# Norms and routing in other slots of the attention steps, another order of its blocks, and no products on zeros in front

**Profiler page.** One profiled execution on the slowest core, in us unless ns is written; L12 is line 12 of the kernel. 1 busy time (PEld: TensorE's weight loads), 2 busy tenths in 40 slices (PEclk: granted clock), 3 DMA queues, 4 the chain that ended last, 5 costly groups with the idle time before them and its releaser, 6 DMA issues.

```text
span 1050.6 us, 16762 instructions
## 1 busy us (share of the span) xinstructions
PE 986.3 (94%) x6248; PEld 877.2 (83%) x6248; DVE 620.9 (59%) x1718; ACT 424.6 (40%) x1076; POOL 175.3 (17%) x140
## 2 busy tenths in 40 slices
PE   4879999999999999999988799999999999999996
PEld 3769889999989999998876587888888888888875
DVE  7578675556555556555644645465555555555566
ACT  3584554433433333535454354342342233233223
POOL 4031113211132112312111300030020021012000
PEclk9799999999999999999999899999999999999999
DMA  7010001100013000000000030113124123213112
GB/s 260 21 51 12 1 2 43 40 1 2 1 53 106 1 2 1 2 1 2 1 1 2 1 117 22 42 62 115 61 64 141 60 60 136 67 61 136 62 49 91
DMA packets 25069, 51.19 MB, mean 49 GB/s; under 512 B 4195, under 2 KB 6629, under 8 KB 24229
## 3 DMA queue, kind: packets, MB, share of 16 engines
q1 hardware_dynamic: 24996, 50.24, 14.5%
HBM read 48.00 MB, written 2.23 MB: 48 GB/s over the span
## 4 chain that ended last, share of the span: by engine, by line
PE 81%; DVE 10%; ACT 7%; issue 2%; DMA 0%; SPq 0%; DVEq 0%; ACTq 0%
PE bank L339 67%; PE bank L400 5%; PE bank L523 4%; PE bank L407 2%; ACT prob L718 1%; ACT xn L659 1%; ACT L653 1%; DVE raw L1264 1%; DVE stats L1020 1%; DVE hh_lo L1268 1%; DVE raw L1256 1%; ACT hh_hi L853 1%; PE bank L370 1%; ACT x L659 1%; PE bank L351 1%
## 5 line engine op out<-in xcount | busy, mean ns | idle before, releaser
L718 ACT ACTIVATE prob<-prob,nbias 128x128 f32<-128x128 f32 x256 | 99.7, 391 | 191.4 <-DVE nbias L1122 191.4
L339 PE MATMUL bank<-hT_hi,wm_hi 128*128 128x512 f32 x400 | 159.8, 400 | 2.9 <-ACT raw L839 2.9
L339 PE MATMUL bank<-hT_hi,wm_lo 128*128 128x512 f32 x400 | 159.2, 398 | 0.0
L339 PE MATMUL bank<-hT_lo,wm_hi 128*128 128x512 f32 x400 | 158.4, 396 | 0.0
L853 ACT ACTIVATE hh_hi<-raw 128x512 fp32r<-128x512 f32 x88 | 55.6, 631 | 209.4 <-DVE raw L1264 209.4
L919 POOL TENSOR_TENSOR prob<-prob,rinv 128x512 f32<-128x512 f32 x64 | 66.6, 1040 | 408.0 <-DVE rinv L1133 408.0
L1256 DVE TENSOR_TENSOR raw<-bank,raw 128x512 f32<-128x512 f32 x100 | 69.0, 690 | 95.1 <-PE bank L339 83.3
L339 PE MATMUL bank<-hT_hi,w_qk_hi 128*128 128x512 f32 x256 | 114.3, 447 | 3.8 <-issue 3.5
L339 PE MATMUL bank<-wm_hi,hh_hi 128*128 128x256 f32 x400 | 113.6, 284 | 3.3 <-DVE hh_lo L1268 3.3
L339 PE MATMUL bank<-wm_hi,hh_lo 128*128 128x256 f32 x400 | 113.1, 283 | 0.0
L339 PE MATMUL bank<-wm_lo,hh_hi 128*128 128x256 f32 x400 | 113.0, 282 | 0.0
(11 more groups left out here) (146 smaller groups left out, 2212.6 us busy)
## 6 DMA issues: line engine op xcount, KB each, us to landing
raw_m<-in_w_moe SPq DMA_DIRECT2D x6, 1920.0 KB, 8.3
weight<-cw_rows SPq DMA_DIRECT2D x80, 128.0 KB, 2.9
raw<-in_w_att SPq DMA_DIRECT2D x32, 256.0 KB, 3.1
weight<-cw_rows SPq DMA_DIRECT2D x16, 224.0 KB, 2.9
weight<-cw_rows SPq DMA_DIRECT2D x16, 192.0 KB, 2.8
weight<-cw_rows SPq DMA_DIRECT2D x16, 160.0 KB, 2.6
x<-in_xT SPq DMA_DIRECT2D x4, 512.0 KB, 5.8
ctx_sb<-in_ctxT SPq DMA_DIRECT2D x4, 512.0 KB, 9.0
```

What stands on the lines that cost most here:

```text
L339: mm = nc.tensor.matmul(out_ap, stat(a), mov(b), start=first and n == 0, stop=last and n == total - 1, **kw)
L718: ins = nc.scalar.activation(prob[:, b, :], prob[:, b, :], ACT.Exp, bias=nbias[:, b:b + 1], scale=SCALE, accum_out=rowsum[:, b:b + 1])
```

**Timings so far.**

- profiled execution: 1052.36 us
- its span: 1050.6 us
- TensorE busy: 986.3 us (94%)
- VectorE busy: 620.9 us (59%)
- ScalarE busy: 424.6 us (40%)
- GpSimd busy: 175.3 us (17%)
- chain that ended last: PE 81%, DVE 10%, ACT 7%, issue 2%

**Task.**

```python
x = layernorm(x + x @ (Wr + Wc) + bias)        # 256x256 decay matrices, made from two decay values
x = layernorm(x + x * scan(decay, ctx * ctx))  # running sum over the 128 tokens of a sequence
# third block, on x:
h = rmsnorm(x, ln1_w)
q, k, v = h @ wq, h @ wk, h @ wv               # 16 heads of 128
y = x + softmax(causal(q @ k.T / sqrt(128))) @ v @ wo
t = rmsnorm(y, ln2_w)
p = softmax(t @ gate_w.T)                      # 16 experts: the 6 largest, scaled to sum 1, are cw
m = sum_e cw[e] * (silu(t @ eg[e].T) * (t @ eu[e].T)) @ ed[e].T
m += (silu(t @ sg.T) * (t @ su.T)) @ sd.T      # width 176 for an expert, 352 for the shared one
out = layernorm(x + y + m)
```

**Modification.** Attention walks the blocks in the order of WALK: the last two sets of heads leave group 3 out, and both come back for it at the end, so weights are loaded and split for six sets in place of four. All 64 steps are written out, without a loop. Norms and routing go to named slots of the steps ("start", "middle", "end"), the routing of groups 0, 1 and 2 into attention steps. Groups 1 to 3 are multiplied by the decay matrix in plain fp32 from the raw input, and group 3 inside steps 0 and 1; their sums are copied out by ScalarE. The bias comes as one product on two rows. The products on a zeroed tile in front are in the code with a count of 0.

```diff
--- before.py
+++ after.py
...
-STEPS = G * HQ
-VISITS = STEPS // 2
+WALK = ([(0, g) for g in range(4)] + [(1, g) for g in range(4)] + [(2, g) for g in range(3)] + [(3, g) for g in range(3)]
+        + [(2, 3), (3, 3)])
+SETS = [b for b in range(len(WALK)) if b == 0 or WALK[b][0] != WALK[b - 1][0]]
+LAST = HQ * len(WALK)
+ENDS = [max(b for b in range(len(WALK)) if WALK[b][1] == g) for g in range(4)]
+WARM = 0
...
+        def refill(n, back):
+            return (n - back) % HQ == 0 and (n - back) // HQ in SETS[1:]
+        def after(g):
+            return HQ * ENDS[g] + HQ + 2
...
             load_group(x_in, xT, ld_xT, 2)
-            load_group(x_in, xT, ld_xT, 3)
             load_group(ctx_sb, ctxT, ld_ctx, 1)
...
             load_v(0, 0)
+            load_group(x_in, xT, ld_xT, 3)
             load_qk(0, 1)
+            load_group(ctx_sb, ctxT, ld_ctx, 2)
...
-            with sp.Fori(0, QUADS - 1) as i:
...
+            for i in range(1, len(SETS)):
+                quad = WALK[SETS[i]][0]
+                sp.wait_ge(qk_ready[0], i)
+                load_qk(quad, 0)
+                sp.wait_ge(v_ready[0], i)
+                load_v(quad, 0)
...
+                if i == 1:
+                    sp.wait_ge(run_T, 2 * G)
+                    sp.dma_start(raw_m[:], w_moe[0]).then_inc(ld_moe, 16)
+            for g in range(2):
+                sp.wait_ge(cwT_ready, g + 1)
+                sp.dma_start(cw_dram[:, group_of(g)], cwT[:]).then_inc(cw_stored, 16)
...
-            def attend_decay(g):
-                pe.wait_ge(x_lo, g + 1)
-                for half in range(2):
-                    for part in range(2):
-                        nc.tensor.matmul(PREP_PS[g][half][:], ones[:], bias_part[part][:].rearrange("o r n -> o (r n)"),
-                                         start=part == 0, stop=False, skip_group_check=True)
-                    for t in range(TG * g + 2 * half, TG * g + 2 * half + 2):
-                        mm = split_matmul(PREP_PS[g][half][:, cols(t % 2, D)],
+            def attend_decay(g, half, ps):
+                if half == 0:
+                    if g == 0:
+                        pe.wait_ge(x_lo, 1)
+                    else:
+                        pe.wait_ge(ld_xT[g], 16)
+                if g == G - 1 and half:
+                    pe.wait_ge(x_raw, 5)
+                nc.tensor.matmul(ps[:], ones[:], bias_part[:].rearrange("o r n -> o (r n)"), start=True, stop=False,
+                                 skip_group_check=True)
+                for t in range(TG * g + 2 * half, TG * g + 2 * half + 2):
+                    if g == 0:
+                        mm = split_matmul(ps[:, cols(t % 2, D)],
                                           [(lambda a, c=c: x_part[a][:, c, cols(t)], lambda m, c=c: w_part[m][:, c, :])
                                            for c in range(KD)], first=False, last=True, skip_group_check=True)
-                    mm.then_inc(xw_done, 1)
+                    else:
+                        for c in range(KD):
+                            mm = nc.tensor.matmul(ps[:, cols(t % 2, D)], x_in[:, c, cols(t)], wsum[:, c, :], start=False,
+                                                  stop=c == KD - 1, skip_group_check=True)
+                mm.then_inc(xw_done, 1)
...
+            pe.wait_ge(warm_ready, 1)
+            for _ in range(WARM):
+                nc.tensor.matmul(bank[7][:], hT[0][:, 0, 0:P], hT[0][:, 0, 0:N], start=True, stop=True)
+            pe.wait_ge(bias_ready, 4)
             pe.wait_ge(w_lo, KD)
-            pe.wait_ge(bias_ready, 3)
-            attend_decay(0)
-            attend_decay(1)
+            for half in range(2):
+                attend_decay(0, half, PREP_PS[0][half])
+            attend_decay(1, 0, PREP_PS[1][0])
             pe.wait_ge(ld_small, 16 * 2)
             pe.wait_ge(x1_ready, TG)
             for half in range(2):
                 turn_sums(0, half, PREP_PS[0][half])
-            attend_decay(2)
-            attend_decay(3)
+            attend_decay(1, 1, PREP_PS[1][1])
+            for half in range(2):
+                attend_decay(2, half, PREP_PS[2][half])
             pe.wait_ge(xn_ready, TG)
             for c in range(KD):
                 turn_normed(0, c, PREP_PS[0][c])
...
+            def first_norms(n, at):
+                for g in range(1, G):
+                    r = n - HQ * (g - 1)
+                    if (r, at) == (0, "middle"):
+                        if g == 1:
+                            attend_decay(G - 1, 0, O_PS)
+                        turn_sums(g, 0, R_PS)
+                    if (r, at) == (0, "end"):
+                        pe.wait_ge(x_scanned, 2 * g + 1)
+                        turn_sums(g, 1, R_PS)
+                    if (r, at) == ((2, "end") if g == 1 else (3, "middle")):
+                        pe.wait_ge(xn_ready, TG * (g + 1))
+                        pe.wait_ge(x_scanned, 2 * g + 2)
+                        turn_normed(g, 0, R_PS)
+                    if (r, at) == ((3, "middle") if g == 1 else (3, "late")):
+                        pe.wait_ge(h_lo, KD * g + 1)
+                        turn_normed(g, 1, R_PS)
+                if (n, at) == (1, "middle"):
+                    attend_decay(G - 1, 1, O_PS)
+            def routing(n, at):
+                for g in range(G - 1):
+                    r = n - after(g)
+                    if (r, at) == (3, "middle"):
+                        turn_stream(g, 0, (cwT_ready, g) if g else None)
+                    if (r, at) == (3, "late"):
+                        turn_stream(g, 1, (h_lo, KD * (G + g) + 1))
+                    if (r, at) == (4, "late"):
+                        logits(g)
+                    if (r, at) == (5, "middle"):
+                        turn_logits(g)
+                    if (r, at) == (7, "start"):
+                        turn_weights(g)
+            def attention_step(n):
+                g, h = group_at(n), n % HQ
+                if first_of_set(n):
+                    pe.wait_ge(qk_ready[h], set_of(n) + 1)
+                if h == 0 and n < HQ * G:
                     pe.wait_ge(h_lo, KD * g + 1)
...
+                if n == 0:
+                    pe.wait_ge(x_raw, 2)
+                if n >= 1:
                     pe.wait_ge(q_sbuf, n)
...
+                project(n, 0, Q_PS, [0])
+                routing(n, "start")
+                if n == 2:
+                    pe.wait_ge(x_raw, 6)
+                if n >= 2:
+                    weighted_values(n - 2)
+                if h == 0 and n < HQ * G:
                     pe.wait_ge(h_lo, KD * (g + 1))
...
+                project(n, 0, Q_PS, [1]).then_inc(q_done, 1)
+                if n >= 1:
                     pe.wait_ge(k_sbuf, n)
...
+                project(n, 1, K_PS).then_inc(k_done, 1)
+                first_norms(n, "middle")
+                routing(n, "middle")
                 if h % 2 == 0:
...
+                    values(n)
+                elif n >= 3:
+                    project_out(n)
+                first_norms(n, "late")
+                routing(n, "late")
+                if n == 0:
+                    pe.wait_ge(x_raw, 4)
+                if n >= 1:
                     transpose_probs(n - 1)
                 pe.wait_ge(q_sbuf, n + 1)
                 pe.wait_ge(k_sbuf, n + 1)
                 for b in range(TG):
                     mm = nc.tensor.matmul(S_PS[:, cols(b)], qT[:, cols(b)], kT[:, cols(b)], start=True, stop=True)
                 mm.then_inc(s_done, 1)
...
+                first_norms(n, "end")
...
-            for j in range(STEPS):
-                attention_step(QUADS - 1, j, False, last=True)
-                if j in (9, 13):
-                    g = (j - 9) // HQ
-                    turn_stream(g, 1, (h_lo, KD * (G + g) + 1))
-                if j in (10, 14):
-                    logits((j - 10) // HQ)
-                if j == 12:
-                    turn_weights(0)
-            weighted_values(LAST - 2, STEPS - 2)
+            for n in range(LAST):
+                attention_step(n)
+            weighted_values(LAST - 2)
             gate(0, 0, True)
             transpose_probs(LAST - 1)
             up(0, 0, True)
             gate(0, 1, True)
-            weighted_values(LAST - 1, STEPS - 1)
+            weighted_values(LAST - 1)
             up(0, 1, True)
-            turn_weights(1)
-            project_out(QUADS - 1, STEPS + 1, drain=True)
+            project_out(LAST + 1, drain=True)
...
-                if g + 2 < G:
+                if g == 1:
                     if j == 1:
-                        turn_stream(g + 2, 0, (cwT_ready, g + 2))
+                        turn_stream(G - 1, 0, (cwT_ready, G - 1))
                     if j == 2:
-                        turn_stream(g + 2, 1, (h_lo, KD * (G + g + 2) + 1))
+                        turn_stream(G - 1, 1, (h_lo, KD * (2 * G - 1) + 1))
                     if j == 3:
-                        logits(g + 2)
```

(246 more changed lines are left out.)

382 lines of the change are left out of this document (150 added, 232 removed).

**Effect.** Change in run time: -3.7%.

The changed kernel takes 1013.25 us (median of four runs, 1011.83 to 1013.63) against 1052.74 us of the kernel before (four runs of the same session). The ratio is 0.963, with a 95% interval of 0.9586 to 0.9674. The forecast was 1028 us, from 1008 to 1043.

What follows compares the result with a forecast made beforehand. TensorE was taken to bound the kernel, so only the two places where it starves, the front and the end of attention, could give time. The terms -10 + 4 - 9 - 9 - 2 + 3 = -23 gave 1028 us, range 1008 to 1043.

Steps and rivals of the forecast that it cites:

- the front: Before the first attention step: moving groups 2 and 3 behind group 0's second norm starts it some 10 us earlier, about 4 returned.
- the end of attention: From 480 to 620 us: TensorE 20.1 us idle, about 12.6 us by the clock; two gains of 9 us, 3 us back.
- the chain behind the last softmax: Small VectorE operations from 592.71 to 601.85 us, ahead of the last two attention products: taking them off gives 9 us.
- the finer spread of the routings: In the attention steps: three routings spread finer, only group 3's left for the experts, gives another 9 us.
- two more sets of weights: In attention: two more sets to load and split cost ScalarE and GpSimd time, 3 us back.
- The feared collision: Last 14 steps: routings' small operations collide with GpSimd's extra splits, each step loses 2 us, 1056 us; no separate chance given.
- The other step: Before attention: moving the subtraction for x from GpSimd to VectorE, away from a 3.61 us overlapping operation, helps TensorE start earlier.
- the 4 us given back: Early attention steps: group 3's decay matmuls, raw copies and norms now lie there and cost about 4 us.
- The loop: At the loops' ends in attention: writing out all steps gives 2 us.

**Why the prediction was right, and which terms were too small.**

The direction and the two places were right: the forecast put the whole gain in the front and at the end of attention, and there 36.6 of the 39.1 us between the two profiled executions lie. The size was short: 23 us forecast, 39.5 measured. Two terms carry the difference: the end of attention was to give 15 us and gave 26.3, and the front was to give 6 and gave 10.3. (The 64 attention steps are counted from 0, and the time of a step is that of GpSimd's multiplication of its softmax by the inverse sums.)

**The main cause.** The kernel is bound by TensorE, and TensorE starved in the last 13 attention steps and just behind them, where the routing's small operations stood among the softmax's in the queues of VectorE and ScalarE. In the 150 us from step 50 on it was idle for 20.1 us at a granted clock of 0.92; in the changed kernel for 7.5 us at 1.00. That is 32.1 us lost before (20.1 and 0.08 x 150) and 7.5 after: 24.6 us, beside 26.3 measured from step 50 to the end. Of the parts of the change the slots are the largest: with the routing alone back in its old slots, bundled at the ends of the steps, the kernel took 1025.92 us in place of 1013.25, and the time from step 50 to the end went from 562.7 to 576.7 us. With the old order of the blocks alone it took 1015.78, with the split of the first experts' weights late 1016.62, with these three 1028.6, and with VectorE's addition of the attention outputs back at the ends of the steps as well 1034.26, against 1049.85 to 1052.74 (three medians) of the kernel before. With these four parts back the time from step 50 to the end was 584.3 us, against 589.1 in the kernel before. The span of the kernel before is 16.4 us longer than that kernel's: 9.1 us by step 16 (the front and the norms), 2.5 more by step 50 (the loop), and 4.8 behind it, where the idle time is the same and the mean clock 0.03 lower.

**How an old slot stalls TensorE.** In the kernel before, a VectorE operation of 0.17 us that needs ScalarE's squares stood ahead of the copy of the transposed probabilities; VectorE waited for the squares up to 7.1 us at a time, 19.0 us in three waits, and TensorE waited for the copy 13.9 us in eight. The changed kernel has the squares in the middle of one step and the variance at the start of the next, and the first wait is gone. The Trainium skill's page "PSUM — Partial Sum Buffer" says, under "Engine vs sequencer instructions", that the queues of ScalarE, VectorE and GpSimd are strictly first in, first out; the trace agrees: with the old slots put back, the ready copy started 0.08 us after the operation that had been waiting 6.76 us. That wait is not the whole of it: with only these two operations put back VectorE again waited 14.9 us, but the kernel took only 4.3 us more. The rest of what the old slots cost is not explained. With the old slots alone put back VectorE also waited 12.9 us for the bundled evictions at the ends of the steps, where the changed kernel has 3.0; but in the kernel before that wait was 3.1 us, so it is not where that kernel lost its time.

**The end of attention, forecast 18 us less 3, measured 26.3.** The forecast read the loss rightly (20.1 us idle and 12.6 us by the clock from 480 to 620 us) and then took a little over half of it: 9 us for the chain behind the last softmax and 9 for the finer spread of the routings. The term that was too small is the second. From step 50 to step 63 the kernel gained 16.7 us: TensorE's idle time in these steps went from 14.5 us to 3.8, and the clock came back whole, 0.93 to 1.00. The waits that remained were few: for the copied probabilities TensorE waited 1.2 us in two pieces, where it had been 13.9 in eight.

**The chain of the routing behind the last softmax, forecast 9 us.** It did go: from the last softmax to the end the kernel gained 9.6 us. But it was no free gain. In the profiled execution with the old order of the blocks the time behind the last softmax was 11.0 us longer, some 5 of them by half clock, and the last 13 steps were 5.2 us shorter. That execution was the slowest of four; by the medians the kernel as a whole was only 2.5 us slower, with intervals that overlap.

**Three microseconds charged for two more sets of weights.** The feared collision of small VectorE operations with GpSimd did not come at the end of attention: GpSimd was busy for 44.56 of the 150 us from step 50 on in place of 31.09, but in the last 13 steps of the changed kernel none of VectorE's elementwise operations on 128x4 numbers took as long as half a microsecond, and TensorE's idle time fell. What the weights themselves cost was not measured alone; the last 13 steps, which hold them and a third routing, are 5.2 us longer than with the old order. The Trainium skill's page "SBUF — State Buffer" says, under "SBUF: two separate sides", that VectorE and GpSimd share one pair of ports that one of them holds for a whole instruction. The trace agrees where the two do overlap: with the old order, four operations on 128x4 numbers behind the last softmax took 1.05 to 1.22 us each beside GpSimd's multiplication and additions, and the same four 0.16 to 0.17 us each at 532 us of the changed kernel, with GpSimd idle.

**The front, forecast 10 us less 4, measured 10.3 by step 16.** The second norm of group 0 no longer stands behind the statistics of group 2, and the first product of attention came from 46.6 us to 38.5; this is read from the two traces, and no run took it apart. It was 10 us by the forecast and 8.1 here; in four of the kernels with the same front, whose clock stayed at 1.00 from 20 to 40 us where it was 0.74 in the changed one, step 0 came 2 to 3 us earlier still. The code of the front is the same in all of them. The other step failed: beside the subtraction on GpSimd one VectorE operation took 3.61 us before, and 0.29 now, but TensorE did not start earlier, at 13.49 us in place of 13.56, because ScalarE now does two bias copies first, and they wait for a small load that lands at 8.45. And the 4 us given back did not come: from step 0 to step 16 the kernel gained another 3.6 us, and from 46 to 160 us TensorE is idle for 3.6 us in place of 10.0.

**The loop, forecast 2 us, measured 2.5**, on the one step where it jumped back; no run put the loop back alone.

**What to carry to other kernels.**

Where one engine is the limit, the work beside it is to be placed by what stands behind it in its queue: an operation that waits for another engine belongs a slot later than its input, never ahead of a copy that the limiting engine needs. Read the loss of a stage as idle time and clock together: here both came back when the waits went. And when work is moved off a tail, look at the steps that receive it: here the order of the blocks moved work from behind the last softmax into the steps and was worth 2.5 us in all, with intervals that overlap.

**What was not expected of the hardware.**

Nearly the same idle time went with different clocks: from step 50 on TensorE was idle for 20.1 us at 0.92 in the kernel before, and for 20.2 us at 0.95 in the one with four parts put back; 7.5 us went with 1.00 in the changed kernel, and 8.1 us with 0.97 in the one with the old order. So the idle time alone does not give the clock. A kernel whose longest TensorE wait in that window was 2.5 us had 1.00 (the changed one), another with the same longest wait 0.97 (all slots old, with 9.5 us of waits for the copied probabilities in place of 1.2).
